# Input, hidden and denominator transposes in quarter tiles over two row groups, with all engine orders and PSUM banks written anew

## The chip, the cores and the metric

The kernel runs on the 8 cores of one Trainium2 chip. Each core takes 4 of the 32 graphs, and no core talks to another. The metric is the device time of the slowest core in microseconds (us), the median of several executions. The names of the engines in the profile: PE is TensorE (PEld its weight loads), DVE is VectorE, ACT is ScalarE, POOL is GpSimd, SP is the engine that issues the DMA transfers.

## What is computed

Two residual graph layers on x of 32 x 256 x 256 (graphs, nodes, features), all in f32. The first is attention with 8 heads of 32 features under the mask of the adjacency, the second a linear layer whose messages are summed over the neighbours.

```python
def _layernorm(x, axis=-1, eps=1e-05):
    m = jnp.mean(x, axis=axis, keepdims=True)
    v = jnp.var(x, axis=axis, keepdims=True)
    return (x - m) / jnp.sqrt(v + eps)
...
        q = split_heads(h @ Wq.T + bq)
        k = split_heads(h @ Wk.T + bk)
        v = split_heads(h @ Wv.T + bv)
        scale = 1.0 / np.sqrt(D_HEAD)
        scores = jnp.einsum('bhqd,bhkd->bhqk', q, k) * scale
        mask = (adj == 0)[None, None, :, :]
        scores = jnp.where(mask, -jnp.inf, scores)
        attn = jax.nn.softmax(scores, axis=-1)
        out = jnp.einsum('bhqk,bhkd->bhqd', attn, v)
        out = out.transpose(0, 2, 1, 3).reshape(b, n, D_MODEL)
        return out @ Wo.T + bo
...
        mi = jnp.einsum('bkd,od->bko', x, Wi)
        mj = jnp.einsum('bkd,od->bko', x, Wj)
        a = adj.astype(x.dtype)
        deg = a.sum(axis=1)
        out = deg[None, :, None] * (mi + b) + jnp.einsum('ij,bjo->bio', a, mj)
        return out
    h = jnp.maximum(_layernorm(x, axis=-1), 0.0)
    x = x + _L0_gnn_ref(h, adj, L0_gnn_Wq, L0_gnn_bq, L0_gnn_Wk, L0_gnn_bk, L0_gnn_Wv, L0_gnn_bv, L0_gnn_Wo, L0_gnn_bo)
    h = jnp.maximum(_layernorm(x, axis=-1), 0.0)
    x = x + _L1_gnn_ref(h, adj, L1_gnn_W, L1_gnn_b)
```

## The kernel before

Each core works on graphs n = 0 to 3. The 256 nodes of a graph are two tiles t of 128 partitions, the 256 features two chunks c of 128. PSUM is one tensor `banks` of 8 banks, 512 f32 columns wide, and every step names its bank or pair of banks by number. Nothing is scheduled by a program: the order of every engine is written out by hand as a list of calls, each call waits on semaphores for its inputs, and `freed` names the readers that TensorE has to wait for before it writes a bank again.

The steps of one graph, with their helpers:

- `gather_1`, `moments_1` (DVE L477, L483) and `scale_1` (POOL L209, L211) give mean and inverse deviation of each row; `norm_1` (DVE L488 or POOL L224) writes the normalised rows XN.
- `turn_input` (PE L803, four transposes of 128x128 through `turn`) puts XN transposed into one bank. `input_hi` (ACT L320) writes its relu rounded to fp32r, HT's HI half, and `input_lo` (DVE L509) the remainder, the LO half. Both read the bank.
- `project_q`, `project_k` (PE L787) and `project_v` (PE L795) are three products of halves each (HI HI, HI LO, LO HI); `copy_q`, `copy_k`, `copy_v` add the bias on the way out.
- `scores(n, c)` (PE L841) makes four heads in four banks, `row_minima` (DVE L548) masks a head, writes it to PR and takes the minimum of the negated row in one instruction for each tile, `exps` (ACT L343) makes exponentials and row sums.
- `turn_probs(n, u)` (PE L855) turns the exponentials of two heads, in 16 transposes of 64 rows by 128 columns: the rows 0 to 63 go to one bank of a pair and the rows 64 to 127 to the other. `copy_probs` (DVE L557 or ACT L351) copies the pair to PT.
- `weigh` (PE L867) multiplies with V for four heads; `reciprocals`, `spread_reciprocals` and `turn_denominators` (PE L803 again) bring the reciprocal row sums to the same layout, `copy_denominators` copies them, `normalise` (DVE L581) multiplies. `attended_hi` and `attended_lo` (L361, L587, L264, L591) split the result into halves, `project_out` (PE L795) and `add_input` (DVE L600) end the first layer.
- Second layer: statistics and `norm_2` to XN2, `turn_hidden` (PE L803), `hidden_hi` (ACT L366 or DVE L506), `hidden_lo` (DVE L509), `second_layer` (PE L899, 512 columns: both halves of W), `neighbours_hi`, `neighbours_lo`, `add_own` (DVE L636), `aggregate` (PE L912) and `add_aggregate` (DVE L643), then the store by SP.

The first graph's input is handled a tile at a time (t = 0 and 1), and so is the last graph's second layer. A `keep_busy` of 16 matmuls on zeros runs ahead of everything on PE. The scores and the weighing, whose operands are f32, leave two records in the profile for each matmul of the program, and so does a keep_busy matmul.

## Time and profile before

| what | us |
|---|---|
| median of 3 executions | 96.27 (96.05 to 97.25) |
| the profiled execution, its own time | 95.11 |
| its span, slowest core (core 2) | 93.2 |
| spans of the 8 cores | 91.2 to 93.2 |
| PE busy in the span | 82.7 |
| DVE busy | 76.6 |
| ACT busy | 60.5 |
| POOL busy | 38.0 |

The span runs from the first to the last instruction of the slowest core; what lies around it belongs to the execution's time. Busy time counts instructions at work on an engine; the rest is waiting. PE overlaps matmuls with each other and with weight loads, so its sum is modelled. The granted clock in the profile is TensorE's: 1.00 is 2.4 GHz, and its other level is 1.2 GHz.

### The profile page before, as it was taken

To read this page: it belongs to the slowest core of one execution; us is meant where nothing else is said; L and a number is where in the kernel's file an instruction comes from. 1 tells how busy PE (TensorE), PEld (TensorE's weight loads), DVE (VectorE), ACT (ScalarE), POOL (GpSimd) and SP (SyncE) were. 2 spreads that over 40 slices of the span, in tenths; PEclk is the share of its full clock that TensorE was granted. 3 is DMA by queue.
4 is the path that set the end of the run, shared out by engine and by line. 5 is a ranking of instruction groups with operands and counts; after the bars stand their busy time and mean duration, and the time that the engine had idled before them with its cause. 6 is when DMAs were issued, how large, how long until landed. Compare 5 with 4: busy or idle time off the path is not lost.

```text
span 93.2 us, 2429 instructions; the slowest of 8 cores (91.2 to 93.2 us)
## 1 busy us (share of the span) xinstructions
PE 82.7 (89%) x864; PEld 67.4 (72%) x864; DVE 76.6 (82%) x241; ACT 60.5 (65%) x176; POOL 38.0 (41%) x48
## 2 busy tenths in 40 slices
PE   5996791998999799799779999999999999999960
PEld 5994770697987669579479787559976688868850
DVE  0147949899999988899699897879996999799890
ACT  5023466799799695999995967998996270214300
POOL 1075069503189992000801308855158940650000
PEclk9999999759999999999999999999999999999998
DMA  1959996000000000000000000000000000030026
GB/s 14 262 102 295 258 349 264 4 11 0 0 4 0 7 0 0 7 0 0 0 0 0 11 0 0 7 0 0 0 0 11 0 0 0 4 112 7 37 79 225
DMA packets 2749, 4.82 MB, mean 52 GB/s; under 512 B 432, under 2 KB 816, under 8 KB 2736
## 3 DMA queue, kind: packets, MB, share of 16 engines
q1 hardware_dynamic: 2736, 4.66, 17.1%
q8 instruction: 7, 0.11, 0.5%
q14 instruction: 6, 0.05, 0.2%
HBM read 3.61 MB, written 1.05 MB: 50 GB/s over the span
## 4 chain that ended last, share of the span: by engine, by line
PE 60%; DVE 24%; issue 8%; ACT 3%; POOL 1%; DVEq 0%; ACTq 0%; POOLq 0%
PE banks L795 10%; PE banks L787 9%; PE banks L841 9%; PE banks L867 7%; PE banks L781 7%; PE banks L899 6%; PE banks L855 6%; DVE PR L548 5%; PE banks L803 4%; DVE XN L488 3%; DVE HT L509 3%; DVE MJ L626 2%; ACT HT L320 2%; DVE OT L591 1%; PE banks L912 1%
## 5 line engine op out<-in xcount | busy, mean ns | idle before, releaser
L343 ACT ACTIVATE PR<-PR,MN 128x256 f32<-128x256 f32 x64 | 31.6, 498 | 2.0 <-DVE MN L548 2.0
L548 DVE CUSTOM_DVE_ANT_0 PR<-banks,mask 128x256 f32<-128x256 f32 x64 | 23.0, 418 | 3.3 <-PE banks L841 3.2
L343 ACT ACTIVATION_READ_ACCUMULATOR PR<-PR,MN 128x1 f32 x64 | 12.1, 190 | 0.0
L899 PE MATMUL banks<-split_ji,GT 128*128 128x512 f32 x48 | 11.8, 397 | 0.0
L351 ACT ACTIVATE PT<-banks 128x1024 f32<-128x1024 f32 x9 | 9.1, 1024 | 2.9 <-PE banks L855 2.7
L855 PEld LDWEIGHTS banks<-idn,PR 64*128 64x128 f32 x256 | 9.0, 139 | 2.5 <-issue 1.7
L209 POOL TENSOR_SCALAR ve<-mv 128x2 f32<-128x2 f32 (+1 forms) x10 | 2.3, 227 | 20.9 <-DVE mv L483 20.9
L855 PE MATMUL banks<-idn,PR 64*128 64x64 f32 x256 | 10.7, 227 | 0.1
L841 PE MATMUL banks<-K,Q 32*128 32x256 f32 x128 | 9.6, 414 | 1.2 <-DVE V L538 0.6
L899 PEld LDWEIGHTS banks<-split_ji,GT 128*128 128x128 f32 x48 | 8.8, 188 | 2.0
L557 DVE COPY PT<-banks 128x1024 f32<-128x1024 f32 x7 | 8.5, 1221 | 1.3 <-PE banks L855 1.3
L477 DVE BATCH_NORM_STATS2 bn<-X 128x6 f32<-128x256 f32 x16 | 6.2, 418 | 3.4 <-DMA X<-in_x 3.2
L867 PE MATMUL banks<-PT,V 128*32 128x256 f32 x128 | 8.4, 384 | 0.0
L795 PEld LDWEIGHTS banks<-split_v,HT 128*128 128x128 f32 x48 | 7.0, 222 | 1.5 <-issue 1.4
L787 PE MATMUL banks<-HT,split_k 128*128 128x256 f32 x48 | 6.9, 289 | 1.3 <-DVE HT L509 1.3
L841 PEld LDWEIGHTS banks<-K,Q 32*128 32x128 f32 x128 | 6.0, 187 | 2.7 <-issue 2.2
L488 DVE TENSOR_SCALAR XN<-X,mv,rs 128x256 f32<-128x256 f32 x10 | 6.7, 696 | 1.6 <-POOL rs L211 1.6
L224 POOL TENSOR_SCALAR XN<-X,mv,rs 128x256 f32<-128x256 f32 x6 | 7.6, 1268 | 0.7 <-POOL rs L211 0.7
L271 POOL TENSOR_TENSOR X<-X,deg_bias 128x512 f32<-128x512 f32 x4 | 5.2, 1289 | 6.6 <-DVE X L600 6.6
L795 PE MATMUL banks<-split_v,HT 128*128 128x256 f32 x48 | 7.8, 320 | 0.0
L781 PE MATMUL banks<-zeros 128*128 128x128 f32 x32 | 6.8, 407 | 1.0 <-DVE zeros L645 1.0
L787 PEld LDWEIGHTS banks<-HT,split_k 128*128 128x128 f32 x48 | 6.0, 188 | 2.1 <-issue 1.6
(62 smaller groups left out, 143.4 us busy)
## 6 DMA issues: line engine op xcount, KB each, us to landing
X<-in_x SPq DMA_DIRECT2D x4, 256.0 KB, 7.1
out<-X SPq DMA_DIRECT2D x3, 256.0 KB, 2.0
raw_ji<-in_weights SPq DMA_DIRECT2D x1, 512.0 KB, 8.7
rows<-in_bias_rows SPq DMA_DIRECT2D x1, 384.0 KB, 8.2
raw_k<-in_weights SPq DMA_DIRECT2D x1, 256.0 KB, 3.5
raw_q<-in_weights SPq DMA_DIRECT2D x1, 256.0 KB, 5.9
adj_i<-in_adjacency SPq DMA_DIRECT2D x1, 256.0 KB, 6.2
raw_v<-in_weights SPq DMA_DIRECT2D x1, 256.0 KB, 6.9
```

Source lines behind the costliest of these rows:

```text
L343: done = act.activation(PR[n][:, h, t], PR[n][:, h, t], ACT.Exp, scale=-1.0, bias=MN[n][:, h, t:t + 1], accum_out=DEN[n][:, h, t:t + 1])
L351: act.activation(PT[n][:, u], banks[:, pair[0]:pair[1] + 1], ACT.Copy).then_inc(pt_ok[n][u], 1)
L488: done = dve.tensor_scalar(dst[:, i], src[:, i], mv[:, i, 0:1], rs[:, i:i + 1], ALU.subtract, ALU.mult)
L548: done = dve.tensor_tensor_reduce(out=PR[n][:, h, t], in0=by_tile(bank, None)[:, t], in1=mask[:, t], scale=-SCALE, scalar=3e38, op0=ALU.ad ...
L557: dve.tensor_copy(PT[n][:, u], banks[:, pair[0]:pair[1] + 1]).then_inc(pt_ok[n][u], 1)
L781: pe.matmul(banks[:, bank, :P], zeros[:], zeros[:], start=True, stop=True)
L787: done = pe.matmul(dst[:, N * i:N * i + N], w[:, u, k, P * k_out:P * k_out + P], src[:, v, k], start=(m == 0), stop=(m == len(products) - 1))
L795: done = pe.matmul(by_tile(bank, t)[:, i], src[:, u, k, tokens(tile)], w[:, v, k], start=(m == 0), stop=(m == len(products) - 1))
L841: done = pe.matmul(by_tile(banks_of_heads[a], None)[:, t], Q[n][rows_a, c, tokens(t)], K[n][rows_a, c], start=True, stop=True)
L855: done = pe.transpose(banks[:, pair[g], at_col:at_col + P // 2], PR[n][rows_g, h, t, tokens(k)], idn[rows_g, rows_g])
L867: done = pe.matmul(in_chunks(bank, None)[HD * a:HD * a + HD, c].rearrange("p (t g i) -> p t g i", t=TT, g=2), V[n][:, k, HD * h:HD * h + H ...
L899: done = pe.matmul(banks[:, pair[tile]], GT[n][:, u, k, tokens(tile)], split_ji[:, v, k].rearrange("p w f -> p (w f)"), start=(m == 0), st ...
```

## The change

Every 128x128 transpose (`turn`) becomes two transposes of 64 rows, written to two banks of a pair, as `turn_probs` did before. `turned` and `in_halves` give the readers their views: the pair holds blocks of 64 columns, the destination has them interleaved. ScalarE's readers do this in one instruction. VectorE's `relu_lo` does it in two instructions, one for each bank. The order lists of all five engines and the bank numbers are written anew, work of one kind on TensorE standing together more often. Some steps go to another engine: `norm_1(2)` and `spread_reciprocals(0)` to POOL, `spread_reciprocals(2)`, `copy_q(2)` and `neighbours_hi(2)` to DVE, `copy_q(1)`, `attended_hi(1)` and `hidden_hi(0)` to ACT, and one more of the 16 `copy_probs` to DVE (8 instead of 7). `turned_adjacency()` moves on DVE from behind graph 0's first copy to behind `add_own(0)`. The load of X[1] is issued ahead of the adjacency's. The semaphores and buffers nb1 and nb2 are declared and not used.

```diff
+        def turned(pair, t):
+
+            blocks = FC * len(tiles(t))
+            return banks[:, pair[0]:pair[1] + 1, :blocks * (P // 2)].rearrange("p g (k i) -> p g k i", k=blocks)
+
+        def in_halves(a, t):
+
+            if t is None:
+                return a.rearrange("p c (t g i) -> p g (c t) i", t=TT, g=2)
+            return a[:, :, tokens(t)].rearrange("p c (g i) -> p g c i", g=2)
...
             load(bias_cols[:], biases, bias_loaded)
+            load(X[1][:], x[1], x_loaded[1])
             load(adj_i[:], adjacency[0], adj_loaded)
-            load(X[1][:], x[1], x_loaded[1])
...
-            def input_hi(n, t=None, bank=0):
+            def input_hi(n, t, pair):
...
-                act.activation(HT[n][:, HI, :, tokens(t)], in_chunks(bank, t), ACT.Relu).then_inc(hthi_ok[n], 1)
+                act.activation(in_halves(HT[n][:, HI], t), turned(pair, t), ACT.Relu).then_inc(hthi_ok[n], 1)
...
-            def relu_lo(dst, bank, t, ok):
-                dve.scalar_tensor_tensor(out=dst[:, LO, :, tokens(t)], in0=in_chunks(bank, t), scalar=0.0,
-                                         in1=dst[:, HI, :, tokens(t)].bitcast(F32), op0=ALU.max, op1=ALU.subtract).then_inc(ok, 1)
-
-            def input_lo(n, t=None, bank=0):
+            def relu_lo(dst, pair, t, ok):
+
+                for g in range(2):
+                    done = dve.scalar_tensor_tensor(out=in_halves(dst[:, LO], t)[:, g], in0=turned(pair, t)[:, g], scalar=0.0,
+                                                    in1=in_halves(dst[:, HI], t)[:, g].bitcast(F32), op0=ALU.max, op1=ALU.subtract)
+                done.then_inc(ok, 1)
...
-            def turn(bank, src, t, mm):
+            def turn(pair, src, t, mm):
+
                 stand_alone(pe, pe_passed)
                 for c in range(FC):
                     for i, tile in enumerate(tiles(t)):
-                        done = pe.transpose(in_chunks(bank, t)[:, c, P * i:P * i + P], src[:, tile, P * c:P * c + P], idn[:])
+                        for g in range(2):
+                            rows_g = slice(P // 2 * g, P // 2 * g + P // 2)
+                            done = pe.transpose(turned(pair, t)[:, g, len(tiles(t)) * c + i], src[rows_g, tile, P * c:P * c + P],
+                                                idn[rows_g, rows_g])
                 done.then_inc(mm, 1)
...
+            turn_probs(0, 2, (6, 7), freed=((ht_ok[2], 1),))
...
+            turn_probs(1, 1, (6, 7), freed=((ht_ok[3], 1),))
...
+            scores(2, 1, (0, 1, 6, 7), freed=((pt_ok[1][3], 1), (pt_ok[1][2], 1),))
...
+            scores(3, 0, (0, 1, 6, 7), freed=((pt_ok[2][1], 1), (pt_ok[2][0], 1),))
+            turn_denominators(2, (2, 3), freed=((pt_ok[2][3], 1),))
+            weigh(2, 0, bank=4, freed=((pt_ok[2][2], 1),))
```

On VectorE near the beginning, from the normalised rows of graph 0 to the first row minima, the list before reads (XN normalised rows, HT the halves, bn and mv statistics, a number behind a name the instance or the graph; ISA is the masked minimum):

```order
L488 TENSOR_SCALAR XN<-X,mv_0,rs_0 128x256 x2
L509 SCALAR_TENSOR_TENSOR HT<-banks,HT 128x2x128 x2
L453 TENSOR_TENSOR split_q<-raw_q,split_q 128x512
L466 TENSOR_REDUCE deg<-adj_i 128x2
L477 BN_STATS bn_1<-X 128x6 x2
L462 TENSOR_SCALAR mask<-adj_i 128x512
L483 BN_AGGR mv_1<-bn_1 128x2 x2
L548 ISA PR,MN<-banks,mask 128x256
L548 ISA MN 128x1
L548 ISA PR,MN<-banks,mask 128x256
L548 ISA MN 128x1
L488 TENSOR_SCALAR XN<-X,mv_1,rs_1 128x256 x2
```

In the changed kernel the same stretch of VectorE reads:

```order
L501 TENSOR_SCALAR XN<-X,mv_0,rs_0 128x256 x2
L521 SCALAR_TENSOR_TENSOR HT<-banks,HT 128x2x64 x4
L466 TENSOR_TENSOR split_q<-raw_q,split_q 128x512
L490 BN_STATS bn_1<-X 128x6 x2
L496 BN_AGGR mv_1<-bn_1 128x2 x2
L479 TENSOR_REDUCE deg<-adj_i 128x2
L475 TENSOR_SCALAR mask<-adj_i 128x512
L501 TENSOR_SCALAR XN<-X,mv_1,rs_1 128x256 x2
L561 ISA PR,MN<-banks,mask 128x256
```

Graph 1's statistics moved ahead of the two readers of the adjacency, and its normalised rows ahead of the first row minima; the LO halves of graph 0 are four instructions.

On TensorE, from the last projections of keys and queries to the scores of graph 3, before (L787 projections, L841 scores, L855 probabilities turned, L803 denominators turned, L795 output or value projection, L867 weighing; counts are of program instructions):

```order
L787 MATMUL banks<-HT,split_k 128x256 x12
L787 MATMUL banks<-HT,split_q 128x256 x12
L841 MATMUL banks<-K,Q 128x256 x8
L855 MATMUL banks<-idn,PR 128x64 x16
L803 MATMUL banks<-idn,RDX 128x128 x4
L855 MATMUL banks<-idn,PR 128x64 x16
L795 MATMUL banks<-split_o,OT 128x256 x12
L855 MATMUL banks<-idn,PR 128x64 x16
L795 MATMUL banks<-split_v,HT 128x256 x12
L855 MATMUL banks<-idn,PR 128x64 x16
L841 MATMUL banks<-K,Q 128x256 x8
```

The corresponding stretch of the changed kernel on TensorE:

```order
L794 MATMUL banks<-HT,split_k 128x256 x12
L794 MATMUL banks<-HT,split_q 128x256 x12
L866 MATMUL banks<-idn,PR 128x64 x32
L852 MATMUL banks<-K,Q 128x256 x16
L878 MATMUL banks<-PT,V 32x256 x16
L802 MATMUL banks<-split_o,OT 128x256 x12
L813 MATMUL banks<-idn,RDX 128x64 x8
L794 MATMUL banks<-HT,split_q 128x256 x12
L802 MATMUL banks<-split_v,HT 128x256 x12
L866 MATMUL banks<-idn,PR 128x64 x64
L852 MATMUL banks<-K,Q 128x256 x8
```

All four transposes of graph 2's probabilities now stand in one piece of 64 instructions, both scores of graph 2 follow each other, and the denominators are eight quarter transposes where there were four full ones.

## Rows read from the trace of the kernel before

**Rows 1.** Spans and mean granted clock of each core

```profile
core 2: 93.2 us, clock 0.978
...
core 5: 92.7 us, clock 1.000
```

**Rows 2.** Busy time of each engine, the page's first part

```profile
PE 82.7 (89%) x864; PEld 67.4 (72%) x864; DVE 76.6 (82%) x241; ACT 60.5 (65%) x176; POOL 38.0 (41%) x48
```

**Rows 3.** Busy time by stretch, core 2: engines, granted clock, DMA share, GB/s

```profile
16.30:20.00 3.70, 3.70 (x28) 2.86 (x29) 3.29 (x21) 3.15 (x12) 1.19 (x1) 0.65 0.03 7
16.00:72.00 56.00, 53.12 (x673) 42.64 (x676) 50.59 (x184) 48.88 (x151) 24.87 (x27) 0.97 0.01 3
```

**Rows 4.** Timeline of TensorE: start, duration (us), instruction, idle time before it

```profile
12.18 1.15 PE L841 MATMUL banks<-K,Q 32*128 32x256 f32 x16
...
16.28 0.63 PE L803 MATMUL banks<-idn,XN 128*128 128x128 f32 x4 [2.05 <-DVE XN L488]
16.84 1.56 PE L841 MATMUL banks<-K,Q 32*128 32x256 f32 x16
18.33 2.79 PE L795 MATMUL banks<-split_v,HT 128*128 128x256 f32 x12
...
34.48 1.69 PE L795 MATMUL banks<-split_v,HT 128*128 128x256 f32 x12
```

**Rows 5.** Chain that ended last, in order of time: start, duration (us), what

```profile
54.96 0.64 PE banks L855 x16
55.60 1.00 PE banks L867 x16
56.60 1.14 PE banks L855 x32
57.75 0.59 PE banks L803 x4
...
60.52 1.86 PE banks L867 x32
```

**Rows 6.** Timeline of all engines in the head and just behind it

```profile
10.42 0.68 DVE L466 TENSOR_REDUCE deg<-adj_i 128x2 f32<-128x512 int32 x1
...
11.01 0.74 DVE L477 BATCH_NORM_STATS2 bn<-X 128x6 f32<-128x256 f32 x2
...
12.00 0.24 DVE L483 BATCH_NORM_AGGREGATE mv<-bn 128x2 f32<-128x6 f32 x2
...
12.75 0.71 POOL L211 TENSOR_TENSOR rs<-ve,minus_half 128x2 f32<-128x2 f32 x1
...
13.43 1.28 POOL L240 TENSOR_TENSOR split_v<-raw_v,split_v 128x512 fp32r<-128x512 f32 x1
...
14.23 1.91 DVE L488 TENSOR_SCALAR XN<-X,mv,rs 128x256 f32<-128x256 f32 x2
...
16.74 0.08 DVE L548 DVE_READ_ACCUMULATOR2_ANT MN<- 128x1 f32 x1
...
23.44 0.74 DVE L488 TENSOR_SCALAR XN<-X,mv,rs 128x256 f32<-128x256 f32 x2
```

**Rows 7.** Groups by shape: xcount | busy us, mean ns | idle before, releaser

```profile
L548 DVE CUSTOM_DVE_ANT_0 PR<-banks,mask 128x256 f32<-128x256 f32 x64 | 23.0, 418 | 3.3 <-PE banks L841 3.2
L557 DVE COPY PT<-banks 128x1024 f32<-128x1024 f32 x7 | 8.5, 1221 | 1.3 <-PE banks L855 1.3
...
L509 DVE SCALAR_TENSOR_TENSOR HT<-banks,HT 128x512 fp32r<-128x512 f32 x3 | 2.1, 686 | 0.3 <-ACT HT L320 0.3
...
L581 DVE TENSOR_TENSOR OF<-banks,RS 128x256 f32<-128x256 f32 x2 | 0.8, 420 | 0.1
...
L320 ACT ACTIVATE HT<-banks 128x512 fp32r<-128x512 f32 x3 | 1.8, 591 | 1.1 <-PE banks L795 1.0
```

**Rows 8.** Timeline before the tail: the last spread and the last weighing

```profile
70.19 0.43 DVE L569 COPY RDX<-RD 128x512 f32<-128x512 f32 x1
...
72.91 1.07 PE L867 MATMUL banks<-PT,V 128*32 128x256 f32 x16
```

More of the change, by code:

```diff
@@ L415, in _ @@
             exps(2, 4)
-            copy_probs(1, 3, (4, 5))
-            copy_q(3, bank=1)
             exps(2, 5)
@@ new lines, in _ @@
+            row_minima(2, 0, bank=2)
+            row_minima(2, 1, bank=3)
+            row_minima(2, 2, bank=5)
+            row_minima(2, 3, bank=4)
+            row_minima(2, 4, bank=0)
+            row_minima(2, 5, bank=1)
+            row_minima(2, 6, bank=6)
+            add_input(0, bank=4)
+            copy_denominators(1, (0, 1))
+            gather_2(0)
+            row_minima(2, 7, bank=7)
+            moments_2(0)
+            normalise(1, bank=2)
+            copy_v(3, bank=5)
+            reciprocals(2)
@@ L720, in _ @@
[L720 to L728 removed]
+            normalise(2, bank=4)
+            row_minima(3, 3, bank=7)
+            row_minima(3, 4, bank=5)
+            row_minima(3, 5, bank=0)
+            add_input(1, bank=1)
+            row_minima(3, 6, bank=2)
@@ L810, in turn_input @@
                 await_readers(freed)
-                turn(bank, XN[n], t, ht_mm)
+                turn(pair, XN[n], t, ht_mm)
             def project_q(n, c=None, bank=0, freed=()):
@@ L988, in _ @@
-            second_layer(3, 1, pair=(7, 7))
-            aggregate(2, bank=6)
-            aggregate(3, 0, bank=0)
-            aggregate(3, 1, bank=3)
+            keep_busy(15, bank=0)
+            turn_input(0, 0, (0, 1))
+            keep_busy(1, bank=2)
+            turn_input(0, 1, (2, 3))
+            project_k(0, 0, bank=2)
+            project_q(0, 0, bank=4)
+            project_q(0, 1, bank=5)
+            scores(0, 0, (7, 0, 1, 3))
+            project_k(0, 1, bank=6)
+            turn_input(1, None, (4, 5), freed=((q_ok[0], 2),))
@@ new lines, in _ @@
+            project_k(2, bank=3, freed=((min_ok, 9),))
+            scores(1, 1, (0, 1, 2, 4), freed=((min_ok, 11), (pt_ok[0][1], 1),))
+            turn_probs(0, 3, (6, 7), freed=((pt_ok[0][2], 1),))
+            project_v(2, bank=5, freed=((min_ok, 12),))
+            turn_input(3, None, (6, 7), freed=((pt_ok[0][3], 1),))
+            weigh(0, 0, bank=0, freed=((min_ok, 13),))
+            weigh(0, 1, bank=0)
+            turn_probs(1, 0, (1, 2), freed=((min_ok, 15),))
+            turn_probs(1, 1, (6, 7), freed=((ht_ok[3], 1),))
@@ new lines, in _ @@
+            turn_denominators(0, (3, 4))
+            project_k(3, bank=5, freed=((v_ok, 3),))
+            project_q(2, bank=4, freed=((r_ok[0], 1),))
+            turn_probs(1, 2, (0, 1), freed=((of_ok, 1),))
+            turn_probs(1, 3, (6, 7))
+            scores(2, 0, (2, 3, 5, 4))
+            scores(2, 1, (0, 1, 6, 7), freed=((pt_ok[1][3], 1), (pt_ok[1][2], 1),))
+            weigh(1, 0, bank=2, freed=((min_ok, 17),))
+            weigh(1, 1, bank=2)
+            project_out(0, bank=4, freed=((min_ok, 20),))
@@ new lines, in _ @@
+            weigh(2, 0, bank=4, freed=((pt_ok[2][2], 1),))
+            weigh(2, 1, bank=4)
+            scores(3, 1, (5, 0, 2, 3), freed=((r_ok[2], 1), (min_ok, 25),))
+            project_out(1, bank=1, freed=((min_ok, 26),))
+            turn_hidden(0, None, (4, 5), freed=((min_ok, 29),))
+            turn_probs(3, 0, (6, 7))
+            project_out(2, bank=0, freed=((min_ok, 30),))
+            second_layer(0, pair=(4, 5))
+            turn_probs(3, 1, (2, 3), freed=((min_ok, 32),))
+            turn_probs(3, 2, (0, 1), freed=((x1_ok, 3),))
@@ new lines, in _ @@
+            turn_probs(3, 3, (6, 7), freed=((pt_ok[3][0], 1),))
+            turn_denominators(3, (2, 3), freed=((pt_ok[3][1], 1),))
+            weigh(3, 0, bank=0, freed=((pt_ok[3][2], 1),))
+            weigh(3, 1, bank=0)
+            turn_hidden(1, None, (5, 6), freed=((mib_ok, 1),))
+            turn_hidden(2, None, (2, 3), freed=((r_ok[3], 1),))
+            aggregate(0, bank=1)
+            project_out(3, 0, bank=7)
+            project_out(3, 1, bank=4)
+            second_layer(1, pair=(5, 6))
```

378 lines of the change are left out of this document (155 added, 223 removed).

## The prediction

> **What bounds the kernel now.** I read first the spans of the cores: core 2 is the slowest, 93.2 us, and core 5 comes to 92.7 with its clock at full rate all the time [rows 1]. The profiled execution took 95.11 us, so 1.9 lie around the span; it stands 1.16 below the median of 96.27. The sum is made against 95.11, and its difference is then put on 96.27. Second, the busy times: TensorE 82.7, VectorE 76.6, ScalarE 60.5 [rows 2]. Three engines are that full, so the question is who waits for whom in which stretch. Third, busy time by stretch [rows 3]. From 16 to 72 us TensorE is busy 53.12 of 56.00, VectorE 50.59 and ScalarE 48.88: in the middle TensorE leads and the other two follow closely. Fourth, who waits for whom: VectorE's row minima wait 3.2 us in all for scores [rows 7], so VectorE's gaps are mostly a late TensorE. Fifth, the head: TensorE stands still for 2.05 us before it turns the second graph's input at 16.28 [rows 4], because that graph's normalised rows came late from VectorE: 1.91 us for two instructions while GpSimd worked beside it, where the same two took 0.74 later [rows 6].
>
> **TensorE's work.** In the chain of the kernel before, 16 quarter transposes take 0.64 and 32 take 1.14 [rows 5]. So one costs 0.50/16 = 0.031, and entering this kind costs 0.64 - 0.50 = 0.14. A group of four full transposes costs 0.59 [rows 5]. Twelve such groups (48 instructions) go: 12 x 0.59 = 7.1. 96 quarter transposes of the very form of the rows come: 96 x 0.031 = 3.0. Eight of their blocks stand apart from the probabilities' transposes and pay an entry: 8 x 0.14 = 1.1. Saved: 7.1 - 4.1 = 3.0. The order also merges work of one kind: probabilities' transposes from 12 blocks to 8, and the weighing from 7 blocks to 4 (one weighing 1.00, two 1.86 [rows 5], so again 0.14 an entry): 7 x 0.14 = 1.0. TensorE's work falls by 4.0, about 3.3 of it before 72 us. Two keep_busy matmuls standing elsewhere change nothing: their count is the same 16.
>
> **VectorE's work.** Every LO half is now read in two instructions. Two of 256 columns take 2 x 0.42 = 0.84, one of 512 takes 0.686 [rows 7]. So a full group costs up to 0.16 more, and nothing more if the second overlaps the first's end; I take 0.16, as the shape with 64-element runs is not in the trace. The first graph's two half groups cost the same 0.16 each, on the path of the head. Below nothing I don't go: no row makes a split reader cheaper. Up to 72 us: four full groups, +0.6. Eight copies of probabilities instead of seven, +1.2 [rows 7]. Going to other engines or to the end: norm_1(2) -0.7 [rows 6], hidden_hi(0) -0.7 and the cast of the adjacency -0.6 (both like one of 512 columns [rows 7]), attended_hi(1) -0.4 (an estimate from the 256-column row, since it reads no bank). copy_q(1) for copy_q(2) and one spread for another are even. Sum -0.6 (-1.2 if the split costs nothing): VectorE does not get less work worth speaking of. ScalarE reads a pair of banks in one instruction as before; its 0.591 for 512 columns [rows 7] I leave as it is; bound 0 to 0.16 each, as for VectorE's split, though it is one instruction. It is hidden where ScalarE isn't last. ScalarE gains attended_hi(1) and hidden_hi(0) (1.2) and loses a copy (1.0): even.
>
> **The head.** X[1] now leaves SP before the adjacency, and gather_1(1) and moments_1(1) stand ahead of degrees(). Neither the reduction over the adjacency at 10.42 nor the statistics of X[1] at 11.01 waited for its data [rows 6]; the one is now issued a place later and needed 1.0 later, the other a place earlier and needed 0.6 earlier. So both should be there. The moments of X[1] are ready at 10.42 + 0.74 + 0.24 = 11.4; GpSimd's two steps took from 12.24 to 13.46 before [rows 6], 1.1 to 1.2, so they end at 12.5 to 12.6, and norm_1(1) runs to 13.3, ahead of GpSimd's weight_lo("v") at 13.43 [rows 6]. Then minima (0,0) and (0,1) from 13.54 on: 23.0/64 = 0.36 a tile [rows 7], about 0.7 a head, so they end at 14.95; before, the second ended at 16.82 [rows 6], and in the count below I take 16.74, where its reduction was over. TensorE meanwhile has turned the second input and starts scores(0, 1) at 15.05 instead of 16.84 [rows 4]. Gain 1.8. If norm_1(1) meets weight_lo("v") after all, it costs 1.91 - 0.74 = 1.17 of that.
>
> **From there to the last weighing.** VectorE's minima (0,1) to the spread of the last reciprocals took 53.9 (16.74 to 70.62 [rows 6, 8]), of which it was idle 5.4 (56.00 - 50.59 [rows 3]): 48.5 of work, now 47.9. The start is 1.8 earlier. With no idle time the gain would be 1.8 + 5.4 + 0.6 = 7.8. TensorE would allow this: 53.1 - 3.3 = 49.8. ScalarE too: 49.1. Putting the three orders against each other by hand with the durations above, VectorE is the one that lags nearly all the time and has 1.6 of gaps, mostly before scores(2, 0) and around the copies of graph 2; and margins between TensorE's end and VectorE's start are only 0.2 to 0.5 in about 14 places. A handoff costs 0.14 that the hand count left out (the pause before TensorE resumes after a copy). 14 x 0.14 = 2.0. So idle 3.6, and the gain 7.8 - 3.6 = 4.2. I choose this middle value because the two ends, 1.6 and 5.4 of idle time, are what the hand count and the trace give.
>
> **The tail.** From the end of weigh(3, 1), 73.98, to the span's end are 19.2 us [rows 8]. add_own(0) (two of 256 columns, 0.84 [rows 7]) and the cast (0.6) now stand ahead of normalise(3), and four groups of split readers add up to 0.6; the transposes there save about 0.8, add_own(0) is gone from its old place (0.84), and the second-layer matmuls, which carry the stretch, are unchanged. Net +0.1, with -0.7 to +1.4 as bounds.
>
> **Sum.** 4.2 - 0.1 = 4.1: span 89.1, execution 91.0, median 96.27 - 4.1 = 92.2.
>
> **Rules weighed.** Rows: 16 row-grouped transposes write two banks and are then read by one instruction over both; a turn of an input used one bank, now two. "TensorEngine Tiling (Array Packing)" of the Trainium skill, Gotcha 1: PSUM Pressure, says row tiles must write to different banks and so raise the pressure on them. It speaks against this change; its way out is the last rival below. Rows again: the clock was granted at 0.65 between 16.3 and 20 [rows 3], after the standstill of 14.2 to 16.3; scores took 1.56 there and project_v 2.79, against 1.15 and 1.69 at the full rate [rows 3, 4]: 1.5 us on this core, none on core 5. "TensorE: Matmul & The Clock Gate" of the Trainium skill, Part 4: PE-mode transpose, says that transposes don't count as engine activity in the same way as matmuls. By that, 64 transposes in one piece could let the clock fall; the block of probabilities (x64) below is where. Against it, the clock's mean over 16 to 72 us is 0.97 [rows 3], which is little more than that one fall, and blocks of 32 transposes lie in that stretch; a block of 64 the trace doesn't have.
>
> **Rivals.**
> - *Nearly no idle time*: 1.6 remains, gain 6.1, **90.2**. For it: the hand count. Against it: each margin of 0.2 must hold. 0.17.
> - *The clock falls* once in the new long block of transposes (49 to 56 us by my count) at the price seen, 1.5: **93.7**. For it: the clock fell once already. Against it: it fell after idle time, and the new order has no gap over 0.5 there. 0.09.
> - *The orders move, the waits stay*: VectorE is as idle as before (5.4) and norm_1(1) meets weight_lo("v") (1.2). Gain 7.8 - 5.4 - 1.2 - 0.1 = 1.1: **95.2**, within 2%. VectorE's work hardly changed, and before it was busy nine tenths; that speaks for it. The 3.2 it waited for scores speaks against it. 0.20.
> - *Banks bind, slower*: each pair is held until ScalarE's HI read (0.59) and VectorE's two LO reads (0.84), 1.43, or a copy. Six groups of TensorE in the middle wait directly for such a release: turn_probs(0, 2) and (1, 1), scores(2, 1) and (3, 0), turn_denominators(2), weigh(2, 0). If nothing hides it, 6 x 1.43 = 8.6 against the 6.1 of the first rival: **98.8**. It decides from 1.3 a place on (6.1 + 1.9 over six). Against it: by my count scores or a weighing of 1.1 to 1.9 lie between in four of six. 0.09.
>
> **Numbers.** The forecast has 0.45, with its own range 91.0 to 93.6. Over 2% faster means under 94.3, and 2% is about what can be told from no change. Faster: 0.45 + 0.17 + 0.09 = 0.71; within: 0.20; slower: 0.09. The range reaches from the first rival to the third, 90.0 to 95.6.
>
> **What would show it.** Right: turn groups of 8 quarter transposes take 0.25 to 0.4; scores(0, 1) begins near 15; norm_1(1) takes under 1 us; VectorE's wait for scores falls below 1.5; TensorE's busy time is near 78; VectorE is idle some 3.6 from the head to the last spread. Wrong: a pause of TensorE over 1 us for a reader of a pair, a low clock after 50 us, or split readers well above 0.84.

## The result and the profile after

| what | before | after |
|---|---|---|
| median (range) | 96.16 (95.19 to 97.25) | 89.34 (87.41 to 92.23) |
| ratio, 95% interval | | 0.912 (0.899 to 0.925) |
| profiled execution | 95.11 | 92.23 |
| spans of the 8 cores | 91.2 to 93.2 | 84.5 to 90.4 |

The changed kernel is faster by 6.8 us, more than the 4.1 forecast and 0.66 beyond the low end of the range. The ratio and its interval leave out the slow executions, those over 1.5% above a kernel's fastest, here two of the changed kernel's four, so it says 8.4 us where the medians say 6.8. First the spans of the cores of the kernel after, as in [rows 1]:

```profile
core 2: 84.5 us, clock 0.993
core 3: 87.0 us, clock 0.980
...
core 7: 90.4 us, clock 0.962
```

The profiled execution was the longest of the four, and its slowest core stands alone; what happened on core 7 is read further down. So the comparison with [rows 1] is made on core 2: 93.2 before, 84.5 after, 8.7 us less. The page itself is that of core 7. Its busy line, to be put beside [rows 2], and VectorE's row minima, beside [rows 7]:

```profile
PE 79.9 (88%) x912; PEld 66.6 (74%) x912; DVE 75.3 (83%) x249; ACT 59.0 (65%) x176; POOL 41.2 (46%) x50
...
L561 DVE CUSTOM_DVE_ANT_0 PR<-banks,mask 128x256 f32<-128x256 f32 x64 | 22.9, 417 | 0.7 <-PE banks L852 0.7
```

VectorE waited 3.2 for scores and now waits 0.7. The stretch between the head and the last spread of reciprocals, on core 2 (columns as in [rows 3]):

```profile
15.50:61.00 45.50, 44.80 (x628) 37.36 (x628) 43.91 (x169) 44.00 (x146) 26.69 (x27) 1.00 0.01 5
```

TensorE stands still for 0.7 of 45.5 us and VectorE for 1.6; before, in 56.0 us, it was 2.9 and 5.4 [rows 3]. VectorE on core 2, from the second graph's normalised rows on (L501 is norm_1, L561 a row minimum, L521 a split reader, L485 the degree bias, L582 the last spread):

```profile
11.60 0.74 DVE L501 TENSOR_SCALAR XN<-X,mv,rs 128x256 f32<-128x256 f32 x2 [0.61 <-POOL rs L223]
...
13.62 0.09 DVE L561 DVE_READ_ACCUMULATOR2_ANT MN<- 128x1 f32 x1
...
15.00 0.75 DVE L521 SCALAR_TENSOR_TENSOR HT<-banks,HT 128x256 fp32r<-128x256 f32 x2
...
27.57 0.52 DVE L485 TENSOR_SCALAR deg_bias<-rows,deg 128x256 f32<-128x256 f32 x2
...
60.99 0.43 DVE L582 COPY RDX<-RD 128x512 f32<-128x512 f32 x1
```

Three stretches come out of it, cut as in the prediction. **To the end of minima (0, 1)**: 16.74 before [rows 6], 13.62 now, 3.1 gained. Some 0.9 of that is not the new order's: on core 2 the second half of the first graph's normalised rows took 1.35 us before (from 6.97, beside GpSimd's weight_lo("k") from 6.91) and 0.41 after, and on cores 0 and 1 of the kernel after, where it took 1.34 and 1.37, the second graph's rows start at 12.64 and 12.36, not 11.60. **From there to the end of the last spread**: 53.9 before [rows 6, 8], now 61.42 - 13.62 = 47.8, 6.1 gained. **The rest**: 22.6 before, 23.1 now, 0.5 lost. Together 8.7. TensorE on core 2 in the head, around the long block of transposes and at the tail:

```profile
13.86 1.15 PE L852 MATMUL banks<-K,Q 32*128 32x256 f32 x16 [0.64 <-DVE MN L561]
14.93 1.68 PE L802 MATMUL banks<-split_v,HT 128*128 128x256 f32 x12
...
38.53 1.15 PE L852 MATMUL banks<-K,Q 32*128 32x256 f32 x16 [0.25 <-ACT PT L364]
...
46.53 2.32 PE L866 MATMUL banks<-idn,PR 64*128 64x64 f32 x64
49.20 1.15 PE L852 MATMUL banks<-K,Q 32*128 32x256 f32 x16 [0.35 <-ACT PT L364]
...
63.07 1.93 PE L878 MATMUL banks<-PT,V 128*32 128x256 f32 x32
```

Scores(0, 1) begin at 13.86 instead of 16.84 [rows 4], and take 1.15, not 1.56, since TensorE no longer stands still for 2.05 ahead of them. In the middle its waits for a pair of banks are 0.25 and 0.35. The last weighing ends at 65.00; from there to the end are 19.5 us, before 19.2.

**Core 7** is 5.9 us behind core 2, and all of it arises at the head. All engines on it, from 13.4:

```profile
13.38 1.26 POOL L252 TENSOR_TENSOR split_v<-raw_v,split_v 128x512 fp32r<-128x512 f32 x1
13.44 2.62 DVE L501 TENSOR_SCALAR XN<-X,mv,rs 128x256 f32<-128x256 f32 x2 [0.60 <-POOL rs L223]
...
16.21 0.69 PE L813 MATMUL banks<-idn,XN 64*128 64x64 f32 x8 [2.26 <-DVE XN L501]
...
17.58 2.09 PE L852 MATMUL banks<-K,Q 32*128 32x256 f32 x16 [0.68 <-DVE MN L561]
19.60 2.93 PE L802 MATMUL banks<-split_v,HT 128*128 128x256 f32 x12
```

GpSimd's weight_lo("v") starts 0.06 us ahead of VectorE's norm_1(1), and the two instructions that take 0.74 on core 2 take 2.62, each of them 1.35; the second starts at 14.7, just behind GpSimd's next instruction (14.61):

```profile
L501 DVE TENSOR_SCALAR XN<-X,mv,rs x2: 1346/1350/1353, 13.4 to 14.7; 128x256 f32<-128x256 f32 x2
```

TensorE waits 2.26 for them and then works at a granted clock of 0.50 (16.2 to 22.5 us), its level of 1.2 GHz: scores 2.09 for 1.15, project_v 2.93 for 1.68. So of the 5.9 us 1.8 are a later start of these rows (13.44, not 11.60), 1.9 the collision and 2.2 the clock. In the 1.8 lie the same collision one step earlier (1.35 for 0.41, behind weight_lo("k")) and a wait of 0.62 for the data of X[1]. On core 2 the order was the other one by 0.40:

```profile
12.00 1.47 POOL L252 TENSOR_TENSOR split_v<-raw_v,split_v 128x512 fp32r<-128x512 f32 x1 [0.44 <-ACT split_v L321]
```

Here GpSimd pays, 1.47 for 1.28, and nobody waits for it. Both instructions are let go by the same thing, the end of GpSimd's scale_1(1) (10.60 + 0.96 on core 2, 12.45 + 0.96 on core 7): GpSimd goes on with the next entry of its list, and VectorE gets what it waited for. Where nothing else holds GpSimd, as on core 7, it is ahead by 0.06; on core 2 it had to wait another 0.44 for ScalarE's half of the weight. Cores 3 and 5 (87.0 and 87.1) are long for another reason than core 7: there norm_1(1) took 0.73, but the earlier collision did happen, and the clock stood near 0.5 from about 11 to 14 us, so that project_q(0) took 2.76 and 2.64 us, not 1.60. On cores 0 and 1 the same earlier collision was followed by no fall of the clock, and they come to 85.2 and 85.1.

### The profile page after: what moved, and what is told of

It is laid out like the page before. It is cut to its first block, busy times and chain, and to the rows that moved or that the text cites. A ratio compares the mean times of both kernels' runs of the same rounds, so it can differ in the third digit from the quotient of the medians.

```text
span 90.4 us, 2537 instructions; the slowest of 8 cores (84.5 to 90.4 us)
## 1 busy us (share of the span) xinstructions
PE 79.9 (88%) x912; PEld 66.6 (74%) x912; DVE 75.3 (83%) x249; ACT 59.0 (65%) x176; POOL 41.2 (46%) x50
## 4 chain that ended last, share of the span: by engine, by line
PE 57%; ACT 11%; DVE 10%; DMA 9%; issue 7%; SPq 2%; POOL 1%; DVEq 0%; ACTq 0%; POOLq 0%
PE banks L802 12%; PE banks L910 9%; ACT PR L356 9%; DMA X<-in_x 9%; PE banks L852 8%; PE banks L794 8%; PE banks L866 8%; PE banks L878 6%; PE banks L813 4%; SPq L185 2%; DVE PR L561 2%; DVE MJ L634 2%; DVE XN L501 2%; PE banks L923 1%; DVE X L651 1%
## 5 line engine op out<-in xcount | busy, mean ns | idle before, releaser
L561 DVE CUSTOM_DVE_ANT_0 PR<-banks,mask 128x256 f32<-128x256 f32 x64 | 22.9, 417 | 0.7 <-PE banks L852 0.7
L852 PE MATMUL banks<-K,Q 32*128 32x256 f32 x128 | 10.1, 432 | 1.4 <-DVE MN L561 0.7
L236 POOL TENSOR_SCALAR XN<-X,mv,rs 128x256 f32<-128x256 f32 x8 | 10.3, 1299 | 0.9 <-POOL rs L223 0.9
L866 PE MATMUL banks<-idn,PR 64*128 64x64 f32 x256 | 9.9, 226 | 0.0
L570 DVE COPY PT<-banks 128x1024 f32<-128x1024 f32 x8 | 9.5, 1202 | 0.2 <-PE banks L866 0.2
L852 PEld LDWEIGHTS banks<-K,Q 32*128 32x128 f32 x128 | 6.6, 201 | 3.0 <-issue 2.5
L501 DVE TENSOR_SCALAR XN<-X,mv,rs 128x256 f32<-128x256 f32 x8 | 7.0, 897 | 1.8 <-POOL rs L223 1.8
L364 ACT ACTIVATE PT<-banks 128x1024 f32<-128x1024 f32 x8 | 8.0, 1016 | 0.0
L276 POOL TENSOR_TENSOR OT<-OF,OT 128x512 fp32r<-128x512 f32 x3 | 3.9, 1287 | 8.8 <-ACT OT L374 8.8
L878 PE MATMUL banks<-PT,V 128*32 128x256 f32 x128 | 7.7, 382 | 0.0
```

Of the source, the lines that this page charges most:

```text
L236: done = pool.tensor_scalar(dst[:, i], src[:, i], mv[:, i, 0:1], rs[:, i:i + 1], ALU.subtract, ALU.mult)
L364: act.activation(PT[n][:, u], banks[:, pair[0]:pair[1] + 1], ACT.Copy).then_inc(pt_ok[n][u], 1)
L501: done = dve.tensor_scalar(dst[:, i], src[:, i], mv[:, i, 0:1], rs[:, i:i + 1], ALU.subtract, ALU.mult)
L561: done = dve.tensor_tensor_reduce(out=PR[n][:, h, t], in0=by_tile(bank, None)[:, t], in1=mask[:, t], scale=-SCALE, scalar=3e38, op0=ALU.ad ...
L570: dve.tensor_copy(PT[n][:, u], banks[:, pair[0]:pair[1] + 1]).then_inc(pt_ok[n][u], 1)
L852: done = pe.matmul(by_tile(banks_of_heads[a], None)[:, t], Q[n][rows_a, c, tokens(t)], K[n][rows_a, c], start=True, stop=True)
```

## The experiments

The theory after this reading: the middle got faster because the orders fit each other better, not because transposes are narrower; the head is a race between VectorE and GpSimd, in both kernels. The rivals: the width of the transposes, a different head, less of VectorE's work. Medians in us; every ratio is against the kernel before on the same chip. The intervals are 0.4 to 0.7 us wide to either side, so that differences below some 0.7 us are at the edge of what they tell apart. First the changed kernel again, unaltered.

> The changed kernel, unaltered, for the comparison with the three runs that go with it. Both theories: a core in which GpSimd's weight_lo("v") starts before VectorE's norm_1(1) shows norm_1(1) at about 2.6 us instead of 0.74, and a span of about 90; a core in which it starts after shows a span of about 85. The median lies between 87.4 and 92.

Measured 89.28 (87.30 to 90.05), the kernel before 96.03. The scatter of 2.7 us within one chip comes back. In the profiled execution seven cores come to between 84.4 and 85.6 with norm_1(1) at 0.73 or 0.74, and one, core 1, to 87.5:

```profile
12.32 1.70 DVE L501 TENSOR_SCALAR XN<-X,mv,rs 128x256 f32<-128x256 f32 x2 [0.60 <-POOL rs L223]
12.43 1.45 POOL L252 TENSOR_TENSOR split_v<-raw_v,split_v 128x512 fp32r<-128x512 f32 x1
```

VectorE was ahead by 0.11 here, and still lost: its first instruction took 0.41 and its second, which starts at 12.7, 1.37. The race is run anew at every instruction.

### The race, taken out of both kernels

```diff
+            pool.wait_ge(xn1_ok[0], 2)
             weight_lo("k")
...
+            pool.wait_ge(xn1_ok[1], 1)
             weight_lo("v")
```

GpSimd now lets norm_1 of the first and the second graph go first. In the kernel after:

> The changed kernel with two waits on GpSimd: weight_lo("k") waits for graph 0's normalised rows and weight_lo("v") for graph 1's. Theory: VectorE's f32 tensor_scalar from SBUF stands still when a GpSimd instruction got going first, and this race is what makes some cores long. Then norm_1(0, 1) takes 0.41 instead of 1.35, norm_1(1) takes 0.74 on every core, the first project_k starts about 0.9 earlier on the cores that met it, and the time is 86 to 87.5 with little spread. Rival: the long cores are the die's lower clock or late loads alone; then the spread stays and the time is that of the changed kernel, or 0.5 more, since weight_lo("k") ends later.

Measured 87.25, ratio 0.913 (0.909 to 0.917), with cores between 84.3 and 85.4 in the profiled execution and norm_1(1) at 0.73 or 0.74 on all eight. The same two lines in the kernel before:

> The kernel before with the same two GpSimd waits and nothing else. Theory: norm_1(1) falls from 1.9 to about 0.75 and norm_1(0, 1) from 1.35 to 0.41, TensorE's standstill before graph 1's input shrinks by about 1.2, and the time falls by 1.5 to 2.5 below the kernel before: a third of what the change brought was there for the taking. Rival: TensorE's later waits take it back, less than 0.7.

Measured 92.88, ratio 0.974 (0.967 to 0.981). On core 0 of the first of the two, VectorE and GpSimd:

```profile
12.16 0.73 DVE L503 TENSOR_SCALAR XN<-X,mv,rs 128x256 f32<-128x256 f32 x2 [0.61 <-POOL rs L223]
...
12.98 1.27 POOL L252 TENSOR_TENSOR split_v<-raw_v,split_v 128x512 fp32r<-128x512 f32 x1 [0.85 <-DVE XN L503]
```

By the medians the race costs the kernel before 3.2 us and the kernel after 2.0. By the ratios it is 2.5 (1.000 to 0.974) and nothing (0.912 and 0.913): in the kernel before norm_1(1) met GpSimd on all eight cores of the profiled execution (1.88 to 1.91 us on seven, 0.95 on core 0), so every execution pays, while in the kernel after it is lost on single cores of some executions, and without the waits the best executions are as short (87.30, 87.41) as with them (87.02). What the waits take from the changed kernel is its scatter. GpSimd's wait of 0.85 costs nothing. From here on both are compared with the race out: 92.88 against 87.25, 5.6 us.

### The width of the transposes, alone

The fast version (with the waits) with 128x128 transposes, one bank and single readers put back; orders and bank numbers stay.

```diff
-                        for g in range(2):
-                            rows_g = slice(P // 2 * g, P // 2 * g + P // 2)
-                            done = pe.transpose(turned(pair, t)[:, g, len(tiles(t)) * c + i], src[rows_g, tile, P * c:P * c + P],
-                                                idn[rows_g, rows_g])
+                        done = pe.transpose(in_chunks(pair[0], t)[:, c, P * i:P * i + P], src[:, tile, P * c:P * c + P], idn[:])
```

> As e2_pool_waits, but every input, hidden and denominator transpose is again one of 128x128 into the first bank of the pair, with its readers in one instruction; orders and banks stay. Theory (TensorE's saving counts where it is as full as VectorE): TensorE's work +3.0, VectorE's -0.8 (ten groups at 0.06 to 0.1), so the time is 1.0 to 2.5 above e2_pool_waits. Rival (VectorE alone binds): 0 to 0.5 above, or even below.

Measured 88.11, ratio 0.921 (0.917 to 0.926), between what theory and rival had expected. The quarter transposes are worth 0.9 of the 5.6 us; the other 4.8 belong to all that was written anew beside them: the orders, the banks and the steps given to other engines, called the orders from here on. What the quarter transposes would bring in the old orders was not run. Why so little shows in the chains of waits of core 2. With full transposes:

```profile
33.37 0.59 PE banks L810 x4
33.96 2.87 PE banks L794 x24
...
51.13 0.59 PE banks L810 x4
```

and with quarter ones, at the same places:

```profile
33.23 0.25 PE banks L815 x8
33.48 3.07 PE banks L796 x24
...
50.86 0.39 PE banks L815 x8
```

The turn behind other 64-row transposes falls from 0.59 to 0.25, but the 128-row matmuls behind it now take 3.07 instead of 2.87: entering that kind costs 0.20 there. Of 0.34, 0.14 is left. Behind 32-row scores it is 0.59 to 0.39. Where both neighbours are 128-row matmuls there is nothing to be had; the timelines, full width first, then quarter:

```profile
43.77 0.60 PE L810 MATMUL banks<-idn,RDX 128*128 128x128 f32 x4
44.12 1.68 PE L794 MATMUL banks<-HT,split_q 128*128 128x256 f32 x12
```

```profile
43.59 0.46 PE L815 MATMUL banks<-idn,RDX 64*128 64x64 f32 x8
43.98 1.70 PE L796 MATMUL banks<-HT,split_q 128*128 128x256 f32 x12
```

From one start to the next it is 0.35 against 0.39.

### What the orders do, and where

Windows of core 2 from the start of scores(0, 1) to the end of the last weighing: the kernel before with the waits, then the new orders at full width, then all of the change.

```profile
14.75:71.50 56.75, 52.96 (x694) 41.87 (x694) 51.71 (x182) 49.50 (x153) 28.72 (x30) 1.00 0.01 4
```

```profile
13.97:66.26 52.29, 51.05 (x693) 41.74 (x694) 49.67 (x181) 49.10 (x155) 32.52 (x32) 1.00 0.03 11
```

```profile
14.35:65.51 51.16, 50.04 (x722) 41.29 (x724) 49.55 (x185) 48.88 (x156) 32.22 (x32) 1.00 0.02 7
```

The orders take 4.5 us out of this stretch: TensorE's idle time falls from 3.8 to 1.2 and its busy time by 1.9. The tail is the same (19.1 and 19.0 from the last weighing on). The busy time shows in the groups by form; before with the waits, then the change with them:

```profile
L857 PE MATMUL banks<-idn,PR 64*128 64x64 f32 x256 | 10.7, 227 | 0.1
...
L869 PE MATMUL banks<-PT,V 128*32 128x256 f32 x128 | 8.4, 384 | 0.0
...
L805 PE MATMUL banks<-idn,XN 128*128 128x128 f32 x32 | 5.4, 280 | 1.2 <-DVE XN L490 0.9 <-issue 0.3
...
L805 PE MATMUL banks<-idn,RDX 128*128 128x128 f32 x16 | 2.6, 285 | 0.5 <-issue 0.5
```

```profile
L868 PE MATMUL banks<-idn,PR 64*128 64x64 f32 x256 | 9.9, 226 | 0.0
...
L880 PE MATMUL banks<-PT,V 128*32 128x256 f32 x128 | 7.7, 382 | 0.0
...
L815 PE MATMUL banks<-idn,XN 64*128 64x64 f32 x64 | 3.9, 234 | 0.8 <-issue 0.7
L815 PE MATMUL banks<-idn,RDX 64*128 64x64 f32 x32 | 1.8, 231 | 0.4 <-issue 0.4
```

The same 256 transposes and 128 weighing records cost 1.5 less standing in fewer blocks (9.9 and 7.7 also with full transposes). The turns lose 2.3 in their own rows.

### Single pieces of the new orders

**Merging in the old order.** The kernel before with the waits; two of graph 1's probability blocks joined, and three of graph 2's ahead of a weighing.

```diff
             turn_probs(1, 1, (6, 7), freed=((of_ok, 1),))
-            turn_denominators(1, bank=3, freed=((min_ok, 21),))
             turn_probs(1, 2, (4, 5), freed=((min_ok, 22),))
+            turn_denominators(1, bank=3, freed=((min_ok, 21),))
...
-            weigh(1, 0, bank=0, freed=((min_ok, 25),))
             turn_probs(2, 2, (2, 3), freed=((r_ok[1], 1),))
             turn_probs(2, 3, (4, 5), freed=((pt_ok[2][1], 1),))
             turn_denominators(2, bank=6, freed=((min_ok, 27),))
+            weigh(1, 0, bank=0, freed=((min_ok, 25),))
             weigh(1, 1, bank=0)
```

> The kernel before with the two GpSimd waits, and TensorE's work of one kind put together in two places: turn_probs(1, 1) and (1, 2) with turn_denominators(1) behind them, and turn_probs(2, 1) to (2, 3) in one piece with weigh(1, 0) moved to weigh(1, 1). Three entries of 0.14 go. Theory (merging is worth its entries on TensorE): 0.3 to 0.5 below e6_before_waits' 92.9. Rival (in an order that was not made for it, the moved group's readers are late, as in e9_apart): 0 to 1.5 above it.

Measured 93.31, ratio 0.975 (0.969 to 0.981), against 92.88 without it: no gain, as the rival said. TensorE's queue stands behind a transpose whose bank is not free:

```profile
43.56 0.71 PE L857 MATMUL banks<-idn,PR 64*128 64x64 f32 x16 [1.17 <-issue]
```

The profile names no releaser here, but the row minima that free this pair (`min_ok` 22) end at 43.46, 0.10 before.

**Splitting in the new order.** The fast version with the block of 64 taken apart.

```diff
-            project_q(3, bank=3)
-            project_v(3, bank=5)
             turn_probs(2, 0, (0, 1), freed=((r_ok[1], 1),))
+            project_q(3, bank=3)
             turn_probs(2, 1, (6, 7), freed=((min_ok, 24),))
+            project_v(3, bank=5)
```

> e2_pool_waits with graph 2's first two transposes of probabilities taken out of the block of 64 and put ahead of project_q(3) and project_v(3): the block falls into 16, 16 and 32. Two entries more, 0.14 each by the chain of the kernel before: TensorE +0.28. Theory (the merging is worth its entries where TensorE is on the path): +0.1 to +0.3. Rival (order of the copies matters more): lower than e2_pool_waits by up to 0.5, as ScalarE's and VectorE's copies can start 1.5 to 3 us earlier, or higher by over 0.5, as turn_probs(2, 0) then holds TensorE's queue for exps(2, 1).

Measured 89.67, ratio 0.933 (0.927 to 0.940), 2.4 above the fast version (2.0 by the ratios), as the rival had it: over 0.5. Two entries of 0.14 don't cost that:

```profile
46.76 0.71 PE L868 MATMUL banks<-idn,PR 64*128 64x64 f32 x16 [1.18 <-issue]
...
52.17 1.21 PE L868 MATMUL banks<-idn,PR 64*128 64x64 f32 x32 [0.83 <-issue]
```

turn_probs(2, 0) now comes before the reader of its pair (r_ok[1], not exps(2, 1) as expected) is done: that copy ends at 46.65, the transposes start at 46.76. It holds both projections behind it, VectorE then waits 2.7 for project_v, and turn_probs(2, 2), which takes the bank of project_v(3), waits for VectorE's copy out of it (to 52.07). In both experiments the position against a release outweighs the merging, so neither of them measures what merging alone is worth.

**The head.** The fast version with the old beginning (the adjacency's load first again):

```diff
-            gather_1(1)
-            moments_1(1)
             degrees()
+            gather_1(1)
             mask_edges()
-            norm_1(1)
+            moments_1(1)
             row_minima(0, 0, bank=7)
+            norm_1(1)
```

> e2_pool_waits with the beginning of the kernel before: the adjacency loaded ahead of X[1], the degrees ahead of X[1]'s statistics, and row_minima(0, 0) ahead of norm_1(1). Theory (the head's order itself is worth what is left after the GpSimd waits): norm_1(1) starts 0.7 to 1.3 later and scores(0, 1) as well, so +0.7 to +1.3. Rival (the contention was the whole of the head's term): under +0.3.

Measured 88.20, ratio 0.920 (0.913 to 0.926): the new beginning is worth 0.9 there (0.7 by the ratios). The kernel before, race out, with the new beginning, the same lines the other way round, and one wait for the bank that is now released later:

```diff
-            scores(0, 1, (2, 7, 0, 3))
+            scores(0, 1, (2, 7, 0, 3), freed=((min_ok, 1),))
```

> The kernel before with the two GpSimd waits (as e6_before_waits, 92.9) and the new kernel's beginning: X[1] loaded and its statistics taken ahead of the adjacency's work, norm_1(1) ahead of row_minima(0, 0). scores(0, 1) then also waits for row_minima(0, 0), whose bank it takes. Theory: TensorE's 0.9 of waiting for norm_1(1) goes, 0.5 to 1.0 below e6_before_waits. Rival (the middle takes it back by waiting for minima): within 0.3 of it.

Measured 92.54, ratio 0.964 (0.960 to 0.969): 0.3 under 92.88 by the medians, 0.9 by the ratios, which were taken on two chips; the table below has a third measure, and it says 0.3.

**The degree bias.** In the kernel before, race out:

```diff
             spread_reciprocals(0)
-            degree_bias()
...
             reciprocals(1)
+            degree_bias()
```

> e6_before_waits with degree_bias() moved on VectorE from ahead of graph 1's first minima, where it takes 1.8 for two instructions beside a busy GpSimd, to behind reciprocals(1), where GpSimd is idle. In the changed kernel the two take 0.52. Theory: the two take 0.5 to 0.6, VectorE is 1.2 ahead at scores(1, 1), and the time falls by 0.5 to 1.2. Rival: TensorE's queue hides it, within 0.3.

Measured 91.99, ratio 0.961 (0.955 to 0.967): 0.9 gained. Groups of the kernel before and of this one:

```profile
L472 DVE TENSOR_SCALAR deg_bias<-rows,deg 128x256 f32<-128x256 f32 x2 | 1.8, 924 | 0.0
```

```profile
L474 DVE TENSOR_SCALAR deg_bias<-rows,deg 128x256 f32<-128x256 f32 x2 | 0.9, 494 | 0.0
```

The two took 0.91, not the 0.5 to 0.6 expected: GpSimd was not idle there, its copy of 0.61 us starts 0.15 after the first of them. And in the changed kernel they take 0.52 although GpSimd works beside them. What it does there, and what it did in the kernel before, where VectorE's two ran from 29.00 to 30.77:

```profile
25.79 2.55 POOL L236 TENSOR_SCALAR XN<-X,mv,rs 128x256 f32<-128x256 f32 x2 [0.24 <-POOL rs L223]
```

```profile
29.30 1.32 POOL L240 TENSOR_TENSOR split_o<-raw_o,split_o 128x512 fp32r<-128x512 f32 x1
```

Beside GpSimd's `TENSOR_SCALAR` the degree bias runs freely (27.57 to 28.09), behind the start of its `TENSOR_TENSOR` the second of the two takes 1.37. So it matters which instruction of GpSimd's is met, and not only that one is.

**Both** in the kernel before:

> The kernel before with the two GpSimd waits, the new beginning (as e8, 0.3 below e6) and degree_bias() later (as e10, 0.9 below e6). Theory (the pieces add up): 1.2 below e6's 92.9, so 91.7, and 3.6 above e1_full_width's 88.1 is left for the rest of the order. Rival (both relieve the same wait): no better than e10's 92.0.

Measured 91.95, ratio 0.961 (0.955 to 0.966): they don't add up. All pieces side by side; the mean span is that of all cores over the executions that the ratio counts, and scatters least:

| version | median | ratio | mean span of the cores |
|---|---|---|---|
| before, race out | 92.88 | 0.974 | 90.5 |
| with the merging | 93.31 | 0.975 | 90.9 |
| with the new head | 92.54 | 0.964 | 90.2 |
| with the degree bias later | 91.99 | 0.961 | 89.8 |
| with both | 91.95 | 0.961 | 89.7 |
| changed, race out | 87.25 | 0.913 | 85.0 |
| with full transposes | 88.11 | 0.921 | 85.6 |
| with the old head | 88.20 | 0.920 | 85.6 |
| with the block of 64 apart | 89.67 | 0.933 | 87.3 |

So of the orders' 4.8 us some 0.9 is found in single pieces, and 3.9 only in the whole order. That steps went to other engines was not tried alone.

### Who binds now

Three doses of spare work in the fast version: the query projections of graphs 2 and 3 done twice (2.9 us of TensorE); five copies on ScalarE (2.05 us); six additions on VectorE (five of 0.42 and one that took 2.09, and as long on every core, 2.5 us in all if it had not met GpSimd). None reaches the output. The edits, one place of each:

```diff
-                by_feature(banks[:, bank], split["q"], HT[n], c, q_mm)
+                by_feature(banks[:, bank], split["q"], HT[n], c, q_mm, again=2 if n >= 2 else 1)
...
+            act.activation(spare_a[:, 0], mask[:, 0], ACT.Copy)
...
+            dve.tensor_tensor(spare[:, 1], mask[:, 0], mask[:, 1], ALU.add)
```

> e2_pool_waits with the query projections of graphs 2 and 3 done twice over, the second time over the first: 24 more matmuls of 256 columns, 1.45 each group, 2.9 in all. Theory (VectorE binds and TensorE has little slack): +1.5 to +2.5. Rival (TensorE alone binds): +2.9. Rival (TensorE has slack): under +1.

> e2_pool_waits with five extra copies of 128x256 on ScalarE into a spare buffer, between the exponentials of graphs 1 to 3. About 0.3 to 0.4 each, 1.5 to 2.0 in all. Theory: ScalarE was busy 44.0 of the 45.5 us in which VectorE was busy 43.9, so it is a second bound: +1.0 to +1.8. Rival (ScalarE follows): under +0.5.

> e2_pool_waits with six extra additions of 128x256 on VectorE into a spare buffer, at six places between the first minima of graph 1 and the middle of graph 3; about 0.35 each, 2.1 in all. Known by now: 2.9 more on TensorE cost 2.7 on the same core, 2.0 more on ScalarE (five of 0.41) 0.2 to 0.5. Theory (VectorE has no slack either, since the orders were fitted to each other): +1.5 to +2.1 over e2_pool_waits. Rival (TensorE alone binds): under +1.0.

| dose | us | ratio (95%) | over the fast version's ratio, in us |
|---|---|---|---|
| TensorE 2.9 | 92.05 | 0.942 (0.930 to 0.955) | 2.8 |
| ScalarE 2.05 | 87.75 | 0.915 (0.909 to 0.922) | 0.2 |
| VectorE 4.2 | 89.43 | 0.933 (0.928 to 0.938) | 1.9 |

TensorE's dose comes back whole, though with an interval of 1.2 us to either side; the mean spans of the cores, 87.9 against 85.0, say the same. Of VectorE's 4.2 about half comes back, which is within the 1.5 to 2.1 that the theory of no slack had expected of a dose of 2.1: VectorE has some slack and not much. ScalarE has slack (0.5 by the medians). On core 2, the longest addition and GpSimd beside it, then TensorE:

```profile
38.22 2.35 POOL L258 TENSOR_TENSOR split_ji<-raw_ji,split_ji 128x1024 fp32r<-128x1024 f32 x1
...
38.75 2.09 DVE L710 TENSOR_TENSOR spare<-mask 128x256 f32<-128x256 f32 x1
...
41.68 1.93 PE L887 MATMUL banks<-PT,V 128*32 128x256 f32 x32 [1.38 <-DVE MN L564]
```

One such collision of 1.67 us becomes a wait of 1.38 on TensorE.

## Why the prediction was right and wrong

- **The step that failed** is in "From there to the last weighing": "14 x 0.14 = 2.0. So idle 3.6". VectorE is idle 1.6 there, just the hand count. The term was added against the hand count on an argument, and 14 such handoffs do not lie in the trace: VectorE waits for TensorE four times there, 0.16 to 0.37 us each. That is 2.0 of the 3.7 by which this stretch (forecast 51.5, measured 47.8) was mis-sized.
- **VectorE's work, "Sum -0.6", 47.9**: measured 46.2 (47.8 less 1.6 idle), the other 1.7. Of this 1.25 is the degree bias, 1.77 before and 0.52 now; its old 1.77 ran into a `TENSOR_TENSOR` of GpSimd's, as norm_1(1) did in [rows 6], and I didn't look for a second such place. The split readers took 0.75 a group, not 0.84: 4 x 0.09 = 0.4. The 48.5 that the sum starts from was misread besides: its 5.4 of idle time are those of 16 to 72 us, and in the stretch itself VectorE was busy 49.2 and idle 4.6. So its work fell by 3.0; 0.6 was forecast, 1.25 and 0.4 are named, and what took the remaining 0.8 is not shown.

```profile
16.82:70.62 53.80, 51.20 (x639) 41.17 (x640) 49.21 (x179) 47.59 (x150) 23.21 (x24) 0.97 0.01 2
```

- **The transposes' width, "Saved: 3.0"**: measured 1.0 of TensorE's busy time from 8 us on (71.5 to 70.5 on core 2). A full group was priced 0.59 everywhere, which holds beside 32- or 64-row work and not between 128-row matmuls (0.35), and the way back into these (0.14 to 0.20) was left out.
- **Merging, "7 x 0.14 = 1.0"**: right in kind, measured 1.5 in its own rows and 2.2 for all of the orders (73.7 to 71.5). In sum TensorE's 4.0 became 3.2 (73.7 to 70.5), near enough by two misses of opposite sign, which is luck.
- **The head, gain 1.8**: 3.1 on core 2, where the second graph's rows came 0.9 earlier than forecast because the collision one step before did not happen; on cores 0 and 1 they came when forecast. The safety margin was wrong: "ahead of GpSimd's weight_lo("v") at 13.43" took that time from the old trace, but weight_lo("v") stands right behind scale_1(1) in GpSimd's own list and moves up with it, to 12.00 on core 2. The condition "if norm_1(1) meets weight_lo("v") after all" was named, but priced 1.17 and as one answer for all cores. It is a race that each core decides for itself, and the metric is the slowest: 2.0 us in the median. Taking it out of the kernel before gives 2.5 to 3.2, more than the width or any single move of the orders brought.
- **The tail, "+0.1"**: +0.3 behind the last weighing, within its bounds.
- **VectorE "lags nearly all the time"**: not borne out as it stands. TensorE's dose came back whole and VectorE's to about half, so both are near the limit and TensorE is the nearer.
- **Rivals.** Nearly no idle time (90.2, 0.17) described the middle; the time lies below it by VectorE's shorter work and the head. The falling clock did not come where it was looked for: the block of 64 transposes ran at 1.00. It came in the head, on cores 3, 5 and 7. "TensorE: Matmul & The Clock Gate" of the Trainium skill, Part 4: PE-mode transpose, would have let one expect less activity in it; one block of 2.32 us is all that this trace shows. The waits did not stay (1.6 of 4.6), and the banks do not bind (0.25 and 0.35 where 1.43 was priced), though a pair asked for too early holds TensorE for 1.2, as two experiments show.

The size came out wrong through the two middle terms, partly hidden by the race. What makes the new orders fit so well beyond the 0.9 found singly stays open: TensorE's idle time fell by 2.6 and its busy time by 1.9, but no single move was found that carries it.

The best version is the changed kernel with GpSimd's two waits: 87.25, ratio 0.913 (0.909 to 0.917). Its best executions are no shorter than those without the waits, but nearly all of them are that short: 87.02 to 87.31 in five of six, and 92.99 in the sixth.

## What to carry to other kernels

Before costing a reorder, look for the same instruction with two durations in one trace: here 0.74 and 1.91, a collision of VectorE with GpSimd that two waits take away, for more than any single reorder here brought. When a step is moved earlier, ask what else the same release lets go: here it let go the instruction that it then collided with. Price a narrower transpose with its neighbours, since the change of kind is paid on the way in and out. When a hand count of three queues gives an idle time, don't pad it on an argument without a row: here the count was right (1.6) and the padding was the largest miss.
